# Lanes ordered batch, state row, head in the recurrent layer, with the readout in 32-row tiles

### What does this kernel compute?

```python
proj = xn @ in_proj_w + in_proj_b
z, x_gate = proj[..., :di], proj[..., di:2 * di]
K = proj[..., 2 * di:3 * di].reshape(b, l, h, hd)     # 16 heads, 16 features
V = proj[..., 3 * di:].reshape(b, l, h, 2)            # two state rows a head
x_conv = _conv_silu(x_gate, conv_w, conv_b)
gates = (x_conv @ gate_w + gate_b).reshape(b, l, 7, h)
Q = (x_conv @ Q_w).reshape(b, l, h, hd)
# K and Q are divided by their norms; a scan over l rotates, decays and updates S[b, h, 2, hd]
retrieved = jnp.einsum('blhsd,blhd->blhs', Y, Q) * sel_C_gate[..., None]
y = retrieved.reshape(b, l, h * 2) @ readout_w        # 32 -> 256, of each batch
# group norm over (l, 16 channels), times silu(z), plus D * x_conv
out = y @ out_w
```

### Which lines change?

The lanes are ordered batch, state row, head. A 32-partition tile then holds one batch, both state rows, so `to_lanes` makes one product of 32 columns for each batch, four for a feature where there were eight; the weights hold the 16 columns twice instead of in a window of zeros. The readout multiplies the 32 lanes of each batch by a 32-row weight, and the four batches write to four banks. One signal tells of all of it, where there were two. The output projection goes to SA instead of SB.

```diff
-WIN = 3 * 16
+LANES = 2 * 16
...
-        w_key_sb = sb("w_key_sb", [P, HD, WIN])
-        w_val_sb = sb("w_val_sb", [P, 2, WIN])
-        w_gate_sb = sb("w_gate_sb", [P, 2, GATES, WIN])
+        w_key_sb = sb("w_key_sb", [P, HD, LANES])
+        w_val_sb = sb("w_val_sb", [P, 2, LANES])
+        w_gate_sb = sb("w_gate_sb", [P, 2, GATES, LANES])
...
-        w_rd = sb("w_rd", [P, NB, DI])
-        w_rs = sb("w_rs", [P, NB, DI])
+        w_rd = sb("w_rd", [P, DI])
+        w_rs = sb("w_rs", [P, DI])
...
-        w_qry_sb = k_f[:, 1:NB, :].rearrange("p b k -> p (b k)").rearrange("p (i d w) -> p i d w", i=2, d=HD)
+        w_qry_sb = k_f[:, 1:3, :].rearrange("p b k -> p (b k)").rearrange("p (i d w) -> p i d w", i=2, d=HD)
...
+        def y_of(i, b):
+            return SB[b // 2][:, b % 2, S * i:S * (i + 1)]
...
-            pool.tensor_scalar(w_rs[:, :, :], w_rs[:, :, :], col("sgn"), 1.0, ALU.mult, ALU.mult)\
+            pool.tensor_scalar(w_rs[:, :], w_rs[:, :], col("sgn"), 1.0, ALU.mult, ALU.mult)\
                 .then_inc(w_rs_signed, 1)
...
-                    nc.scalar.activation(yn[:, i, S * b:S * (b + 1)], SB[0][:, i, S * b:S * (b + 1)], ACT.Identity,
+                    nc.scalar.activation(yn[:, i, S * b:S * (b + 1)], y_of(i, b), ACT.Identity,
...
+            dve.wait_ge(y_done, 1)
             for i in range(2):
-                dve.wait_ge(y_done, i + 1)
                 for b in range(NB):
-                    a = run(V.bn_stats(gn_stats[:, NB * i + b, :], SB[0][:, i, S * b:S * (b + 1)]))
+                    a = run(V.bn_stats(gn_stats[:, NB * i + b, :], y_of(i, b)))
...
-            V.tensor_tensor(x2[:, :, :], SB[1][:, 0, :].rearrange("p (b d) -> p b d", b=NB), x1_plus_norm[:, :, :],
+            V.tensor_tensor(x2[:, :, :], SA[0][:, :].rearrange("p (b d) -> p b d", b=NB), x1_plus_norm[:, :, :],
...
             def to_lanes(dst, weights, src, fresh=False):
 
-                for odd in range(2):
-                    for quad in range(4):
-                        b = 2 * (quad % 2) + odd
-                        last = MM(dst[32 * quad:32 * (quad + 1), :], weights(quad // 2)[:, H - H * odd:WIN - H * odd],
-                                  src[:, S * b:S * (b + 1)], start=(fresh and odd == 0), stop=False,
-                                  skip_group_check=True)
+                for b in range(NB):
+                    last = MM(dst[LANES * b:LANES * (b + 1), :], weights, src[:, S * b:S * (b + 1)], start=fresh,
+                              stop=False, skip_group_check=True)
                 return last
 
...
-            to_lanes(MI[:, 0:S], lambda s: w_val_sb[:, s, :], xr_t)
-            to_lanes(MI[:, S:2 * S], lambda s: w_val_sb[:, 1 - s, :], xr_t).then_inc(value_lanes_done, 1)
+            to_lanes(MI[:, 0:S], w_val_sb[:, 0, :], xr_t)
+            to_lanes(MI[:, S:2 * S], w_val_sb[:, 1, :], xr_t).then_inc(value_lanes_done, 1)
...
-                                    lambda s: w_key_sb[:, d, :], xr_t)
+                                    w_key_sb[:, d, :], xr_t)
...
-                        last = to_lanes(dst[:, S * (g - lo):S * (g - lo + 1)], lambda s: w_gate_sb[:, i, g, :],
+                        last = to_lanes(dst[:, S * (g - lo):S * (g - lo + 1)], w_gate_sb[:, i, g, :],
...
-                to_lanes(bank_cols, lambda s: w_qry_sb[:, 0, d, :], x_conv[:, 0, :], fresh=True)
-                last = to_lanes(bank_cols, lambda s: w_qry_sb[:, 1, d, :], x_conv[:, 1, :])
+                to_lanes(bank_cols, w_qry_sb[:, 0, d, :], x_conv[:, 0, :], fresh=True)
+                last = to_lanes(bank_cols, w_qry_sb[:, 1, d, :], x_conv[:, 1, :])
...
             for i in range(2):
-                for b in range(NB):
-                    MM(SB[0][:, i, S * b:S * (b + 1)], w_rd[:, b, P * i:P * (i + 1)], T["cos_part"][:, :], start=True,
-                       stop=False)
-                    last = MM(SB[0][:, i, S * b:S * (b + 1)], w_rs[:, b, P * i:P * (i + 1)], T["sin_part"][:, :],
-                              start=False, stop=True)
-                last.then_inc(y_done, 1)
+                for w, part in ((w_rd, "cos_part"), (w_rs, "sin_part")):
+                    for b in range(NB):
+                        lanes = slice(LANES * b, LANES * (b + 1))
+                        last = MM(y_of(i, b), w[lanes, P * i:P * (i + 1)], T[part][lanes, :], start=(w is w_rd),
+                                  stop=(w is w_rs))
+            last.then_inc(y_done, 1)
...
-                    last = MM(SB[1][:, 0, S * b:S * (b + 1)], y2[:, i, S * b:S * (b + 1)], w_out_sb[:, i, :],
+                    last = MM(SA[0][:, S * b:S * (b + 1)], y2[:, i, S * b:S * (b + 1)], w_out_sb[:, i, :],
...
-    put("sgn", np.repeat(np.array([-1.0, 1.0], f32), 64))
+    put("sgn", np.tile(np.repeat(np.array([-1.0, 1.0], f32), H), NB))
...
+    twice = lambda w: np.concatenate([w, w], axis=-1)
...
-    lane_bias = np.zeros((HD, 3, 2, NB, H), f32)
+    lane_bias = np.zeros((HD, 3, NB, 2, H), f32)
...
-    w_read = np.zeros((2, 2, NB, H, NB, DI), f32)
+    lane_bias[0, 2] = v_bias
+    lane_bias[1, 2] = v_bias[::-1]
+    w_read = np.zeros((2, NB, 2, H, DI), f32)
     for s in range(2):
-        for b in range(NB):
-            w_read[0, s, b, :, b, :] = rd[:, s]
-            w_read[1, s, b, :, b, :] = rd[:, 1 - s]
+        w_read[0, :, s] = rd[:, s]
+        w_read[1, :, s] = rd[:, 1 - s]
...
-        "w_key": window(w_in[:, 2 * DI:3 * DI].reshape(DM, H, HD).transpose(0, 2, 1)),
-        "w_val": window(w_in[:, 3 * DI:].reshape(DM, H, 2).transpose(0, 2, 1)),
-        "w_gate": window(w_gates),
-        "w_qry": window(a["L0_attn_Q_w"].reshape(2, P, H, HD).transpose(1, 0, 3, 2)),
+        "w_key": twice(w_in[:, 2 * DI:3 * DI].reshape(DM, H, HD).transpose(0, 2, 1)),
+        "w_val": np.stack([w_v.reshape(DM, LANES), w_v[:, ::-1].reshape(DM, LANES)], axis=1),
+        "w_gate": twice(w_gates),
+        "w_qry": twice(a["L0_attn_Q_w"].reshape(2, P, H, HD).transpose(1, 0, 3, 2)),
```

More of the change, by code:

```diff
@@ L511, in _ @@
             for dst, src in ((w_gate_sb[:, :, :, :], w_gate), (w_qry_sb[:, :, :, :], w_qry),
-                             (w_rd[:, :, :], w_read[0]), (w_rs[:, :, :], w_read[1]), (w_out_sb[:, :, :], w_out),
+                             (w_rd[:, :], w_read[0]), (w_rs[:, :], w_read[1]), (w_out_sb[:, :, :], w_out),
                              (ffn_w_sb[:, :], ffn_w), (ffn_at_sb[:, :], ffn_at), (ffn_b_sb[:, :], ffn_b),
@@ L1858 @@
     rd = a["L0_attn_readout_w"].reshape(H, 2, DI)
-    def window(w):
-        out_ = np.zeros(w.shape[:-1] + (WIN,), f32)
-        out_[..., H:2 * H] = w
-        return out_
+    twice = lambda w: np.concatenate([w, w], axis=-1)
     w_in = a["L0_attn_in_proj_w"]
@@ L1876 @@
     v_bias = b_in[3 * DI:].reshape(H, 2).T
-    lane_bias[0, 2] = v_bias[:, None, :]
-    lane_bias[1, 2] = v_bias[::-1][:, None, :]
-    w_read = np.zeros((2, 2, NB, H, NB, DI), f32)
+    lane_bias[0, 2] = v_bias
+    lane_bias[1, 2] = v_bias[::-1]
+    w_read = np.zeros((2, NB, 2, H, DI), f32)
     for s in range(2):
-        for b in range(NB):
-            w_read[0, s, b, :, b, :] = rd[:, s]
-            w_read[1, s, b, :, b, :] = rd[:, 1 - s]
+        w_read[0, :, s] = rd[:, s]
+        w_read[1, :, s] = rd[:, 1 - s]
+    w_v = w_in[:, 3 * DI:].reshape(DM, H, 2).transpose(0, 2, 1)
     arrays = {
@@ L1894 @@
         "w_xz": w_in[:, 0:2 * DI],
-        "w_key": window(w_in[:, 2 * DI:3 * DI].reshape(DM, H, HD).transpose(0, 2, 1)),
-        "w_val": window(w_in[:, 3 * DI:].reshape(DM, H, 2).transpose(0, 2, 1)),
-        "w_gate": window(w_gates),
-        "w_qry": window(a["L0_attn_Q_w"].reshape(2, P, H, HD).transpose(1, 0, 3, 2)),
+        "w_key": twice(w_in[:, 2 * DI:3 * DI].reshape(DM, H, HD).transpose(0, 2, 1)),
+        "w_val": np.stack([w_v.reshape(DM, LANES), w_v[:, ::-1].reshape(DM, LANES)], axis=1),
+        "w_gate": twice(w_gates),
+        "w_qry": twice(a["L0_attn_Q_w"].reshape(2, P, H, HD).transpose(1, 0, 3, 2)),
         "lane_bias": lane_bias.reshape(HD, 3, P),
         "key_bias": key_bias.reshape(P, P), "key_rows": key_rows.reshape(P, HD),
-        "w_read": w_read.reshape(2, P, NB, DI),
+        "w_read": w_read.reshape(2, P, DI),
         "w_out": a["L0_attn_out_w"].reshape(2, P, DM).transpose(1, 0, 2),
```

### Where does the old version spend its time?

The page is one execution under the profiler, slowest core; times in us unless marked ns, Lnnn a source line. Parts: engine busy times, 40 slices in busy tenths (PEclk is TensorE's granted clock), DMA queues, the critical chain, the costliest instruction groups (busy, mean ns, idle before and its releaser), DMA issues.

```text
span 299.7 us, 5490 instructions
## 1 busy us (share of the span) xinstructions
PE 162.7 (54%) x2202; PEld 112.8 (38%) x2219; DVE 187.4 (63%) x546; ACT 82.7 (28%) x125; POOL 72.5 (24%) x112
## 2 busy tenths in 40 slices
PE   0870005148899979797399971999720000007144
PEld 0350001013455546464247961999600000007143
DVE  6895008048877757110785089569988888894561
ACT  2470030003345445555433444002251000000400
POOL 9069600000000000000002024870063577710000
PEclk9996555558999999999659979699995555556575
DMA  5289555555000660000000000000000000000001
GB/s 159 88 112 106 96 60 64 66 71 100 2 4 3 196 245 2 4 2 2 1 0 2 4 3 0 1 4 4 2 1 0 0 0 0 1 0 0 0 0 35
DMA packets 9309, 10.80 MB, mean 36 GB/s; under 512 B 1408, under 2 KB 7728, under 8 KB 9280
## 3 DMA queue, kind: packets, MB, share of 16 engines
q1 hardware_dynamic: 7816, 8.83, 14.5%
q0 software_dynamic: 432, 1.18, 2.7%
q10 hardware_dynamic: 1032, 0.39, 0.9%
HBM read 6.16 MB, written 0.26 MB: 21 GB/s over the span
## 4 chain that ended last, share of the span: by engine, by line
DVE 36%; PE 33%; DMA 15%; ACT 7%; issue 6%; SPq 2%; ACTq 1%; DVEq 0%
DMA q_stack<-q_split 8%; DMA q_stack<-m_t 6%; PE SB L1540 4%; PE SA L1504 4%; DVE dot_terms L1373 4%; PE OT L1561 4%; PE SA L1762 3%; DVE terms L1379 3%; PE SB L1543 3%; DVE k_stack L1336 3%; DVE k_stack L1383 3%; DVE k_stack L1377 3%; DVE k_stack L1340 2%; ACT probs L748 1%; SPq L474 1%
## 5 line engine op out<-in xcount | busy, mean ns | idle before, releaser
L966 DVE CUSTOM_DVE_ANT_0 junk<-SA,mask_neg 128x512 bf16<-128x512 f32 x64 | 42.3, 689 | 43.9 <-PE SA L1504 35.3
L748 ACT ACTIVATE probs<-SB 128x1024 f32<-128x1024 f32 x32 | 32.7, 1024 | 49.2 <-PE SB L1543 27.5
L1504 PE MATMUL SA<-k_stack,q_stack 128*128 128x512 bf16 x55 | 23.6, 447 | 35.1 <-DMA q_stack<-q_split 24.1
L1787 PE MATMUL SB<-probs,w_rd 128*128 128x128 f32 x16 | 4.9, 403 | 50.2 <-DVE probs L1398 50.2
L1540 PE MATMUL SB<-q_stack,k_stack 128*128 128x128 bf16 x256 | 25.5, 224 | 4.9 <-DMA q_stack<-m_t 4.2
L551 POOL MEMSET mask_sb<- 128x24 f32 x1 | 0.1, 122 | 109.6 <-DVE x L1003 109.6
L1504 PEld LDWEIGHTS SA<-k_stack,q_stack 128*128 128x128 bf16 x64 | 6.1, 100 | 48.6 <-issue 31.8
L1540 PEld LDWEIGHTS SB<-q_stack,k_stack 128*128 128x128 bf16 x256 | 19.2, 100 | 13.1 <-issue 5.1
L1787 PEld LDWEIGHTS SB<-probs,w_rd 128*128 128x128 f32 x16 | 4.1, 311 | 51.0 <-DVE probs L1398 51.0
L1543 PE MATMUL SB<-neg_id,mask_bf 128*128 128x512 bf16 x56 | 21.6, 385 | 0.0
L1561 PE MATMUL OT<-probs,v_ones 128*9 128x128 f32 x512 | 20.7, 274 | 1.4 <-ACT probs L748 1.0
(11 more groups left out here) (316 smaller groups left out, 380.5 us busy)
## 6 DMA issues: line engine op xcount, KB each, us to landing
k_stack<-k_split SPq DMA_DIRECT2D x24, 128.0 KB
ctx_sb<-in_ctx_t SPq DMA_DIRECT2D x1, 768.0 KB, 6.5
mask_sb<-in_mask POOLq DMA_DIRECT2D x1, 768.0 KB, 20.3
k_f<-in_w_qry SPq DMA_DIRECT2D x1, 768.0 KB, 5.1
w_rd<-in_w_read SPq DMA_DIRECT2D x1, 512.0 KB, 6.5
w_rs<-in_w_read SPq DMA_DIRECT2D x1, 512.0 KB, 5.2
q_stack<-q_split POOLq DMA_DIRECT2D x3, 128.0 KB, 13.3
q_stack<-q_split SPq DMA_DIRECT2D x3, 128.0 KB
```

The lines of the kernel that those rows point to most:

```text
L748: nc.scalar.activation(probs[:, n % 3, :, :], SB[n % 2][:, :, :].rearrange("p a (c s) -> p (a c) s", c=4), ACT.Exp, scale=SCALE).then_inc( ...
L966: nc.vector.tensor_tensor_reduce(junk[:, n % 2, :], SA[n % 2][:, :], mask_neg[:, b, :], 1.0, -3.0e38, ALU.add, ALU.max, head_maxima[:, b, ...
L1504: nc.tensor.matmul(SA[n % 2][:, :], q_stack[:, h, S * b:S * (b + 1)], k_stack[b][:, h, :], start=True, stop=True).then_inc(score_done, 1)
L1787: MM(SB[0][:, i, S * b:S * (b + 1)], w_rd[:, b, P * i:P * (i + 1)], T["cos_part"][:, :], start=True, stop=False)
```

### What were the times without the change?

| | before |
|---|---|
| time, median of 3 runs | 301.12 us |
| the profiled execution's own time | 301.46 us |
| its span in the profile | 299.7 us |
| TensorE matmuls | 162.7 us (54%), 2,202 records |
| TensorE weight loads | 112.8 us (38%), 2,219 records |
| VectorE | 187.4 us (63%) |
| ScalarE | 82.7 us (28%) |
| GpSimd | 72.5 us (24%) |
| chain that ended last | VectorE 36%, TensorE 33%, DMA 15%, ScalarE 7% |

### What did the forecast say?

TensorE ends the wait in projections and readout, with VectorE's chain the recurrence between: 301.1 - 4.6 (projections) - 2.8 (readout) = 293.7 us, range 291.0 to 297.0 us.

### What happened to the run time?

The edit saved 3.0% of the run time.

| | before | after |
|---|---|---|
| time, median | 301.66 us (4 runs) | 292.38 us (4 runs, 292.20 to 292.76) |
| ratio to before, 95% interval | 1 | 0.9701 [0.9671, 0.9731] |
| span of the profiled execution | 299.7 us | 291.0 us |
| TensorE matmuls | 162.7 us | 151.1 us, 1,707 records |
| VectorE | 187.4 us | 185.7 us |

The kernel became faster by 3.0%.

What follows compares the result with a forecast made beforehand.

Steps and rivals of the forecast that it cites:

- the two stretches that it names: Where TensorE ends the wait: projections from 153.3 to 168.7 us, net 4.6 us off; readout 269.09 to 275.55 us, net 2.8 us.
- Half the projection products (values, keys, gates) on the chain: Projections before the OT gate bank's sigmoid: halved record count removes 5.3 us, less 0.5 and 0.2 us, net 4.6 us.
- keys that would slide into the slow stretch: Key projections: more may run while the granted clock stays at 0.50 until 158.1 us; costs 0.5 us of the gain.
- The key norms: After the projections: TensorE idles longer before them, so they may run slower; costs 0.2 us.
- The queries are worth nothing: Query projections: their 14.2 us halve too, but VectorE does not wait for them, so no gain is counted.
- The readout's products: Readout: 32 records of 32 rows in four banks should overlap, 6.5 us to 2.8 us, removing 3.7 us.
- The group norm statistics of the first half of the channels: Readout: one signal releases both halves, so the first four statistics no longer hide; costs 0.89 us, leaving net 2.8 us.
- The strongest way to miss: Readout row tiles in series, 6.5 us plus 0.9 us statistics, projections only 4 us: about 298 us; within 2% given 0.23.

### Why was the prediction right?

The main cause: TensorE's work fell in the two places where the chain of waits runs through it, by 4.33 us between the first x_gate product and the gates' sigmoid and by 3.55 us in the readout, of 8.7 us between the two profiles. Both rest on the same thing: a product that uses a quarter of TensorE's rows or columns is cheap only where three others run beside it. With all readout products on the same 32 rows their records took 7.19 us instead of 2.09 us, and the gain of the readout was gone. The other 0.8 us of the profiles wasn't tied to the change; it lies in stretches that differ by as much between two runs of the same changed kernel.

- **The time.** Forecast 293.7 us, with a range of 291.0 to 297.0 us; measured 292.38 us. The forecast took 7.4 us off 301.1 us; the two stretches that it names gave 7.9 us, with terms that were off by up to 0.8 us and partly cancelled. The medians differ by 9.3 us, so some 1.4 us of the measured gain (0.8 us between the two profiles) came from outside its account.
- **Half the projection products (values, keys, gates) on the chain, net 4.6 us.** Measured 4.33 us between the first x_gate product and the gates' sigmoid, with a late rise of the clock on both sides. The forecast took 5.3 us off and gave 0.5 us back for keys that would slide into the slow stretch. That term was undersized: the keys took 2.75 us, where half of 3.83 us is 1.9 us, so it was 0.8 us. With an early rise on both sides the halving brought 4.2 to 4.5 us, and 2.6 us in the one trace where TensorE, now early, waited 0.59 us for x_conv (VectorE's convolution of x_gate, the input of the gates) and its clock was down to 1.2 GHz after the wait. The prediction had no such wait in it, and didn't ask when VectorE has x_conv: 9.4 and 9.7 us after the first x_gate product in the two traces where TensorE waited for it. In the profiled changed kernel, with its late clock, TensorE reached the gates only after 12.2 us, so the forecast's sum was not touched; that the wait stayed out of that run was luck.
- **The key norms (32 products of TensorE behind the keys) slower, 0.2 us.** They ran 6.28 us instead of 5.47 us, but from the sigmoid to the Gram sums (64 products of TensorE that the chain of VectorE waits for) it took 18.50 us, against 18.44 us. Before the change they ended 0.74 us before ScalarE used them, after it 0.17 us. The slack held it, and the term was 0.06 us at most. That the Gram sums themselves would run 10.67 us instead of 10.01 us was not foreseen, nor did it matter, as the last point says.
- **The queries are worth nothing.** Right: with the queries' products doubled again, 14.2 us instead of 7.2 us, the stretch from the Gram sums to the readout was 70.8 us, against 71.1 us, and the kernel's time was 0.972 of the kernel before, where the changed kernel had 0.970 and, measured again, 0.980.
- **The readout's products, 6.5 to 2.8 us.** The mechanism was right and the size too careful: 2.1 us, as the overlap is nearly whole. With all products on one group of 32 rows the same records took 7.19 us instead of 2.09 us, so it is the overlap of different rows and not a shorter product: 3.4 times over the whole readout, and four times in its middle, where eight records start every 0.43 us instead of two. The Trainium skill, "TensorE: Matmul & The Clock Gate", section "Why this matters for your kernels", says that a single 32-row product takes as long as one over 128 rows and that the gain is concurrency, 3.07 times for four row tiles of 512 columns. The traces agree on the first (0.21 us a record with 32 rows and with 128) and have the somewhat larger 3.4 times at 128 columns in fp32.
- **The group norm statistics of the first half of the channels, which ran under the products of the second, lose their cover, 0.9 us.** Measured 1.68 us behind the readout instead of 0.89 us, 0.8 us. Net, the readout brought 3.55 us where 2.8 us were forecast; with the readout alone put back the stretch from its first product to the group norm product was 8.20 us again, as before (8.12 us), against 4.57 us in the changed kernel.
- **The strongest way to miss, the readout's 32-row products in series, so that it keeps its 6.5 us and pays the statistics, about 298 us.** It did not come. The kernel with all products on one group of rows is what it describes: its records took 7.19 us, and its time was 0.993 of the kernel before (294.72 us against 297.89 us on the same chip).
- **What stays open.** A second measurement of the changed kernel gave a ratio of 0.9803 [0.9731, 0.9874], the first 0.9701 [0.9671, 0.9731]. The two stretches explain 7.9 us, 2.6%, which the second interval holds and the first doesn't. The first two traces differ by another 0.88 us before the recurrent layer, in code that is the same; over all eight traces the recurrent layer's x_gate product began between 146.8 and 149.6 us. That the smaller weights, which are transferred earlier in the kernel, have a part in it is not excluded: no run changed their size alone. The early clock with its wait for x_conv brings the gain down, but how often it happens was not measured. The stretch from the Gram sums' first product to the readout hardly depends on how long the sums take: it lay between 81.3 and 82.4 us in all eight traces, with 10.01 + 71.93 us before, 10.67 + 71.06 us after, and 9.29 + 72.63 us and 9.48 + 72.49 us in two other traces of four products. In those two, in the kernel before and in the one with the order of the lanes alone, VectorE's chain begins while GpSimd still works on its rotations, and small operations of it take 0.67 to 0.78 us instead of 0.21 us; in the other four traces, where the sums took 10.1 us or more, GpSimd is done in time. So 0.54 us of the 0.87 us that the changed kernel is faster behind the sums is one such operation (0.75 us before, 0.21 us after), paid for by the slower sums. That this overlap keeps the total constant was seen, not tested.

### What carries over to other kernels?

Count the products, not the rows they use. A 32-row product alone cost what a 128-row one does (0.21 us a record at 1.2 GHz), and it was cheap only where three others on other rows went beside it; four 32-column products side by side took about one such time too (58 ns a record at 1.2 GHz). So lay out lanes in groups of 32 that belong together. Value such a change by the stretches in which the chain runs through TensorE: here 7 us of removed query work were worth nothing and 4.3 us before the sigmoid counted in full. Then ask which engine TensorE will catch up with: here it met VectorE's x_conv in two traces of the changed projections, and in one of them its clock was low after the wait.

### What did the runs show of the hardware?

The instant at which the granted clock rises is not fixed by the code: in the same sequence of products it came 2.8 us after the x_gate product in one run and 9.5 us in another of the very same kernel. With eight products a feature, the stretch took 19.1 us with a late rise and 16.6 us with an early one, a difference of more than half of what the change is worth there. Single traces of two kernels can be compared only where the rise falls alike. In one trace the clock fell back to 1.2 GHz 6.8 us after the rise, within an idle time of 0.59 us. In another TensorE waited 0.18 us at the same place, 6.3 us after the rise, and the clock stayed at 2.4 GHz. Whether the wait is the cause of the fall was not tested.

VectorE and GpSimd slow each other when their work falls together behind the Gram sums. With the Gram sums done at 188.6 us, VectorE's chain ran beside GpSimd (all readout products on one group of rows, timeline):

```profile
188.50 3.36 POOL L610 TENSOR_TENSOR k_split<-k_split 128x256 f32<-128x256 f32 x2
...
191.27 0.67 DVE L1326 TENSOR_TENSOR k_stack<-k_stack,q_stack 128x32 f32<-128x32 f32 x1
...
191.94 0.74 POOL L614 TENSOR_TENSOR k_split<-k_split 128x256 f32<-128x256 f32 x1
191.98 0.78 DVE L1328 TENSOR_TENSOR k_stack<-k_stack,q_stack 128x32 f32<-128x32 f32 x1
```

In the changed kernel the Gram sums are done at 192.67 us, GpSimd at 193.24 us, and the first of these operations comes after both:

```profile
192.51 0.73 POOL L614 TENSOR_TENSOR k_split<-k_split 128x256 f32<-128x256 f32 x1
...
195.33 0.21 DVE L1326 TENSOR_TENSOR k_stack<-k_stack,q_stack 128x32 f32<-128x32 f32 x1
```

GpSimd's pair of line 610 took 1.25 us there and 3.36 us beside VectorE's 128x2048 operation. In the four traces with slow small operations, five of them in all, each ended 0.07 to 0.08 us after the GpSimd operation beside it. It looks as if one waited for the other rather than shared with it; no run tests this.
